# Attention stage: head sums of the queries as product columns, first normalisation on ScalarE, squared norms from variances

**Profile.** One profiled execution on the slowest core, in us unless ns is written; L12 is line 12 of the kernel. 1 busy time (PEld: TensorE's weight loads), 2 busy tenths in 40 slices (PEclk: granted clock), 3 DMA queues, 4 the chain that ended last, 5 costly groups with the idle time before them and its releaser, 6 DMA issues. The chain is left out here.

```text
span 1701.8 us, 26481 instructions
## 1 busy us (share of the span) xinstructions
PE 1189.9 (70%) x6392; PEld 936.1 (55%) x6393; DVE 1251.9 (74%) x3269; ACT 653.6 (38%) x1684; POOL 661.4 (39%) x615
## 2 busy tenths in 40 slices
PE   5589899898997700046555199999999999999000
PEld 4578788787886600035444056666766666666000
DVE  4788878888877379967664287777878777776486
ACT  3266556565664500012212034443434444444132
POOL 4253251441532000016777423333333333334496
PEclk9799999999998855566665599999999999999555
DMA  2304124044043038046663511212222121211695
GB/s 84 99 1 136 60 76 136 2 134 134 1 136 112 26 95 322 15 163 212 232 212 111 166 51 53 67 53 62 61 62 61 54 67 51 65 53 35 256 357 183
DMA packets 131234, 180.99 MB, mean 106 GB/s; under 512 B 11756, under 2 KB 109808, under 8 KB 128624
## 3 DMA queue, kind: packets, MB, share of 16 engines
q1 hardware_dynamic: 118512, 146.72, 26.8%
q0 software_dynamic: 12672, 33.71, 5.6%
HBM read 116.15 MB, written 65.28 MB: 107 GB/s over the span
## 5 line engine op out<-in xcount | busy, mean ns | idle before, releaser
L1509 PE MATMUL bank<-arena 128*128 x544 | 240.9, 596 | 0.1
L1528 PE MATMUL bank<-arena 128*128 x1088 | 240.6, 379 | 0.5 <-ACT arena L1556 0.5
L1528 PEld LDWEIGHTS bank<-arena 128*128 128x128 f32 x1088 | 204.1, 190 | 27.0 <-issue 0.7
L1464 POOL DMA_INDIRECT pair_out_scratch<-arena x136 | 137.0, 1008 | 199.3 <-ACT arena L1563 165.5
L1600 DVE TENSOR_TENSOR arena<-bank,arena 128x512 f32<-128x512 f32 x136 | 94.0, 691 | 148.3 <-PE bank L1509 148.3
L1509 PEld LDWEIGHTS bank<-arena 128*128 128x128 f32 x544 | 103.8, 191 | 117.2 <-issue 115.6
L1191 POOL DMA_INDIRECT slots_scratch<-arena x128 | 130.8, 1022 | 50.7 <-issue 40.4
L1550 ACT ACTIVATE arena<-bank 128x256 f32<-128x256 f32 x136 | 45.3, 384 | 249.6 <-PE bank L1499 249.5
L1573 ACT ACTIVATE arena<-arena 128x512 f32<-128x512 f32 x136 | 85.8, 631 | 105.6 <-DVE arena L1621 102.4
L485 PE MATMUL bank<-arena 128*128 128x256 f32 x512 | 118.3, 388 | 9.9 <-DVE arena L384 9.9
L1255 ACT ACTIVATE arena<-bank 128x512 f32<-128x512 f32 x32 | 18.2, 600 | 250.6 <-PE bank L1222 250.1
(11 more groups left out here) (255 smaller groups left out, 2784.6 us busy)
## 6 DMA issues: line engine op xcount, KB each, us to landing
arena<-slots_scratch SPq DMA_DIRECT2D x136, 129.0 KB, 2.1
arena<-x_dram SPq DMA_DIRECT2D x34, 512.0 KB, 4.5
arena<-ctx_rows_dram SPq DMA_DIRECT2D x32, 512.0 KB, 7.3
x_scratch<-arena SPq DMA_DIRECT2D x16, 1024.0 KB, 6.6
arena<-x_scratch SPq DMA_DIRECT2D x32, 512.0 KB, 7.1
arena<-pair_out_scratch SPq DMA_DIRECT2D x32, 512.0 KB, 8.5
arena<-ctx_cols_dram SPq DMA_DIRECT2D x16, 512.0 KB, 9.4
arena<-w_dram SPq DMA_DIRECT2D x16, 512.0 KB, 10.5
```

Source lines behind the costliest of these rows:

```text
L1464: pool.indirect_dma_start(out=pair_out[:, :], out_offset=bass.IndirectOffsetOnAxis(ap=dest_now[j][:, u:u + 1], axis=0), in_=y[j][:, u, :], ...
L1509: ins = pe.matmul(ps[u][:, :], xs_t[:, u, c, :], pick(w1_sb, e[u])[:, :, c, :].rearrange("p e n -> p (e n)"), start=(c == 0), stop=(c == K ...
L1528: ins = pe.matmul(ps[4 + u][:, 0:D], h_t[:, u, c, :], pick(w2_sb, e[u])[:, :, c, :].rearrange("p e n -> p (e n)"), start=(c == 0), stop=(c ...
```

**Starting point.**

- time, median of three: 1704.67 us (1702.46 to 1704.70)
- profiled execution: time / span: 1703.6 us / 1701.8 us
- attention stage (last second normalisation starts): 578.83 us
- one turn in the loop (from query evacuation to query evacuation): 211.97 to 279.32 us
- VectorE / TensorE / GpSimd / ScalarE busy over the span: 74% / 70% / 39% / 38%
- PE transposes of the first normalisation in that turn: 3.36 us from 268.89

**Task.**

```python
x = x + attn(layernorm(x))          # 16 heads of 16
def sparsity_score(Q):              # Q: (B, H, L, 16)
    l2 = norm(Q, axis=-1)
    logp = log_softmax(Q, axis=-1); prob = exp(logp)
    entropy = -sum(prob * log(prob + 1e-09), axis=-1)
    var = jnp.var(Q, axis=-1, ddof=1)
    return 0.5 * l2 + 0.3 * entropy + 0.2 * var
# the 10 queries of the highest score of each head attend, the others give zero
y = layernorm(x)                    # after the attention
D = sqrt(max(aa + bb - 2 * ctx @ y.T, 0))   # aa, bb: squared norms of the rows of ctx and of y
```

**Patch.**

- The query weights and bias get 16 more columns, each the sum of one head's 16 columns, made once by VectorE at the start. The query product is 272 columns wide; the VectorE reduction that summed the queries by head (L755) is gone, and its mean is scaled from the extra columns. The weights are loaded in two transfers.
- The first normalisation goes from VectorE (`x - mean`, times rstd) to ScalarE (`Identity` with scale rstd and bias -mean * rstd). GpSimd makes the bias. ScalarE does it ahead of the square root of the scores instead of VectorE doing it behind the top queries.
- The squared norms of the second normalisation are taken as 256 * var * rstd * rstd. GpSimd makes this in two small operations, ScalarE scales the identity matrix with it, and one matmul with a constant -128 takes the place of two with -0.5. ScalarE's squares of the transposed rows are gone.

```diff
+DQ = D + HEADS
-        q_buf = carve(G, D)
+        q_buf = carve(G, DQ)
...
+                query_sums = sem("query_sums")
+                dve.wait_ge(query_in, 48)
+                for c in range(KC):
+                    dve.tensor_reduce(w_qkv_sb[:, c, D:DQ], w_qkv_sb[:, c, 0:D].rearrange("p (h d) -> p h d", h=HEADS),
+                                      AX.X, ALU.add).then_inc(query_sums, 1)
+                dve.tensor_reduce(b_qv_sb[:, D:DQ], b_qv_sb[:, 0:D].rearrange("p (h d) -> p h d", h=HEADS),
+                                  AX.X, ALU.add).then_inc(query_sums, 1)
...
                         inverse_deviation(pool, n, moments_a, eps_a, rstd_a, norm_next)
+                        pool.wait_ge(rstd_a, n + 1)
+                        pool.tensor_tensor(product_a, norm_next[1][:, :, 0], norm_next[2], ALU.mult)\
+                            .then_inc(product_a_done, 1)
+                        pool.wait_ge(product_a_done, n + 1)
+                        apart(pool)
+                        pool.tensor_scalar(shift_a, product_a, -1.0, None, ALU.mult).then_inc(shift_a_done, 1)
...
                         inverse_deviation(pool, k, moments_b, eps_b, rstd_b)
+                        pool.wait_ge(rstd_b, k + 1)
+                        pool.tensor_tensor(spread_y, moments[:, :, 1], rstd[:, :], ALU.mult).then_inc(spread_y_done, 1)
+                        pool.wait_ge(spread_y_done, k + 1)
+                        pool.tensor_tensor(square_y, spread_y, rstd[:, :], ALU.mult).then_inc(square_y_done, 1)
...
-                        for c in range(KC):
-                            ins = pe.matmul(bank(1, b)[:, 0:P], neg_half[:, :], e_buf[:, b, c, :],
-                                            start=False, stop=(c == KC - 1))
-                        ins.then_inc(dist_psum, 1)
+                        pe.matmul(bank(1, b)[:, 0:P], neg_half_d[:, :], e_buf[:, b, 0, :],
+                                  start=False, stop=True).then_inc(dist_psum, 1)
...
-                        project_rows(f, 0, xnt_ready, q_ready, q_psum)
+                        project_rows(f, 0, DQ, xnt_ready, q_ready, q_psum)
...
+                        act.wait_ge(square_y_done, k + 1)
+                        for b in range(G):
+                            act.activation(e_buf[:, b, 0, :], ident[:, :], ACT.Copy, scale=square_y[:, b:b + 1])
                         for b in range(G):
                             act.wait_ge(ynt_psum, k * G + (b + 1))
-                            act.activation(xn_t[:, b, :, :].rearrange("p c n -> p (c n)"), bank(1, b), ACT.Copy)
-                            act.activation(e_buf[:, b, :, :].rearrange("p c n -> p (c n)"), bank(1, b),
-                                           ACT.Square).then_inc(ynt_ready, 1)
+                            act.activation(xn_t[:, b, :, :].rearrange("p c n -> p (c n)"), bank(1, b), ACT.Copy)\
+                               .then_inc(ynt_ready, 1)
+                    if n is not None:
+                        act.wait_ge(shift_a_done, n + 1)
+                        if not isinstance(n, int) or n > 0:
+                            act.wait_ge(xnt_psum, n * G)
+                        for b in range(G):
+                            act.activation(xn[:, b, :], x_in[:, b, :], ACT.Identity, bias=shift_a[:, b:b + 1],
+                                           scale=norm_next[2][:, b:b + 1]).then_inc(xn_ready, 1)
                     if f is not None:
                         act.wait_ge(l2_in_done, f + 1)
                         act.activation(l2, mean_sq, ACT.Sqrt).then_inc(l2_done, 1)
...
-                        dve.tensor_reduce(head_grid(sum_q), q, AX.X, ALU.add).then_inc(sum_q_done, 1)
-                        dve.wait_ge(sum_q_done, f + 1)
-                        dve.tensor_scalar(mean_q, sum_q, 1.0 / DK, None, ALU.mult).then_inc(mean_q_done, 1)
+                        dve.tensor_scalar(head_grid(mean_q), q_buf[:, :, D:DQ], 1.0 / DK, None, ALU.mult)\
+                           .then_inc(mean_q_done, 1)
                         dve.tensor_reduce(head_grid(max_q), q, AX.X, ALU.max).then_inc(max_q_done, 1)
...
                         top_queries(f)
-                    if n is not None:
-                        normalise(dve, n, lambda b: x_in[:, b, :], lambda b: xn[:, b, :], rstd_a, xn_ready,
-                                  norm_next)
```

More of the change, by code:

```diff
@@ L95, in decoder_layer @@
         head_of_row = sb("head_of_row", [P, HEADS])
-        neg_half = sb("neg_half", [P, P])
+        neg_half_d = sb("neg_half_d", [P, P])
         before = sb("before", [P, P], BF16)
@@ L156, in decoder_layer @@
         ctx_row = carve(G, D)
-        w_qkv_sb = carve(KC, 3 * D)
+        w_qkv_sb = carve(KC, DQ + 2 * D)
         w_o_sb = carve(KC, D)
-        b_qv_sb = carve(2 * D)
+        b_qv_sb = carve(DQ + D)
         b_k_sb = carve(KC)
         b_o_sb = carve(D)
-        sum_q = carve(P)
         max_q = carve(P)
@@ L170, in decoder_layer @@
         ctx_norm = carve(G)
+        spread_y, square_y = carve(G), carve(G)
+        product_a, shift_a = carve(G), carve(G)
         sum_pl = carve(P)
@@ L212, in decoder_layer @@
         made = sem("const_made")
-        weights_in, first_x_in = sem("attn_weights_in"), sem("first_x_in")
+        weights_in, first_x_in, query_in = sem("attn_weights_in"), sem("first_x_in"), sem("query_in")
         with nc.Block() as block:
@@ L216, in _ @@
             def _(sp):
-                sp.dma_start(w_qkv_sb, w_qkv.rearrange("(c p) n -> p c n", p=P)).then_inc(weights_in, 16)
+                for at, cols in ((0, slice(0, D)), (DQ, slice(D, 3 * D))):
+                    sp.dma_start(w_qkv_sb[:, :, at:at + cols.stop - cols.start],
+                                 w_qkv[:, cols].rearrange("(c p) n -> p c n", p=P)).then_inc(query_in, 16)
+                sp.dma_start(b_qv_sb[:, 0:D], b_qv[0:D].partition_broadcast(P)).then_inc(query_in, 16)
                 sp.dma_start(w_o_sb, w_o.rearrange("(c p) n -> p c n", p=P)).then_inc(weights_in, 16)
-                sp.dma_start(b_qv_sb, b_qv.partition_broadcast(P)).then_inc(weights_in, 16)
+                sp.dma_start(b_qv_sb[:, DQ:DQ + D], b_qv[D:2 * D].partition_broadcast(P)).then_inc(weights_in, 16)
                 sp.dma_start(b_o_sb, b_o.partition_broadcast(P)).then_inc(weights_in, 16)
@@ L223, in _ @@
                 load_group(sp, x_in, x, 0, first_x_in)
-                sp.wait_ge(weights_in, 16 * 5)
+                sp.wait_ge(weights_in, 16 * 4)
                 sp.wait_ge(first_x_in, 32)
@@ L269, in _ @@
                 step(pool.memset(ones_bf[:, :], 1.0))
-                step(pool.memset(neg_half[:, :], -0.5))
+                step(pool.memset(neg_half_d[:, :], -0.5 * D))
                 step(pool.memset(tiny[:, :], 1e-9))
@@ L308, in decoder_layer @@
         x_res_ready = sem("x_res_ready")
+        product_a_done, shift_a_done = sem("product_a_done"), sem("shift_a_done")
         xnt_psum, xnt_ready = sem("xnt_psum"), sem("xnt_ready")
@@ L313, in decoder_layer @@
         kt_psum, kt_ready = sem("kt_psum"), sem("kt_ready")
-        sum_q_done, max_q_done, mean_q_done = sem("sum_q_done"), sem("max_q_done"), sem("mean_q_done")
+        max_q_done, mean_q_done = sem("max_q_done"), sem("mean_q_done")
         centred, shifted, expd, squared = sem("centred"), sem("shifted"), sem("expd"), sem("squared")
@@ L338, in decoder_layer @@
         ynt_psum, ynt_ready = sem("ynt_psum"), sem("ynt_ready")
+        spread_y_done, square_y_done = sem("spread_y_done"), sem("square_y_done")
         norm_ready, ctx_row_loaded = sem("norm_ready", FREE), sem("ctx_row_loaded")
@@ L372, in heads, with evacuate @@
         def heads(t):
-            return t.rearrange("p g (h d) -> p g h d", h=HEADS)
+            return t[:, :, 0:D].rearrange("p g (h d) -> p g h d", h=HEADS)
         def per_head(t):
             return t.rearrange("p (g h) -> p g h", g=G).unsqueeze(3).to_broadcast([P, G, HEADS, DK])
-        def evacuate(eng, g, buf, bias, psum, done, seqs):
-            for b in seqs:
+        def evacuate(eng, g, buf, bias, psum, done, width):
+            for b in range(G):
                 eng.wait_ge(psum, g * G + (b + 1))
-                eng.tensor_tensor(buf[:, b, :], bank(0, b), bias, ALU.add).then_inc(done, 1)
+                eng.tensor_tensor(buf[:, b, :], ps[b % BANKS][:, 0:width], bias, ALU.add).then_inc(done, 1)
         with nc.Block() as block:
@@ L478, in transposes, with project_rows @@
                         ins.then_inc(done, 1)
-                def project_rows(g, column, ready, read, done):
+                def project_rows(g, column, width, ready, read, done):
                     for b in range(G):
@@ L484, in project_rows @@
                         for c in range(KC):
-                            ins = pe.matmul(bank(0, b), xn_t[:, b, c, :], w_qkv_sb[:, c, column:column + D],
+                            ins = pe.matmul(ps[b % BANKS][:, 0:width], xn_t[:, b, c, :],
```

(9 more changed lines are left out.)

**After the run.** Slower: a run takes 1.0% more time than it did.

The changed kernel takes 1722.16 us (median, 1720.92 to 1722.97), the kernel before 1703.57 us in the same comparison; the medians lie 18.6 us apart. The ratio of the comparison, which is not the quotient of the two medians, is 1.0102 with a 95% interval of 1.0088 to 1.0117, or 15 to 20 us. The span of the profiled execution is 1720.7 us against 1701.8 us.

The account below looks back on a forecast made before the run. VectorE looks full in the attention stage, but several waits are set elsewhere. Looped turns change by -0.6 to +0.6 us, six by about 0; with first group, last turn and tail the sum is near -2 us: 1704 us, range 1697 to 1711.

Parts of the forecast that it names:

- the pair of terms for this move: Moving the first normalisation: Identity passes on ScalarE add 0 to 1.2 us a turn; VectorE gains 1.6 us.
- The passes ahead of the square root: ScalarE: eight Identity passes ahead of the square root, 0.3 to 0.48 us each in sequence, add 0 to 1.2 us.
- the strongest way to a slower kernel: ScalarE passes take the full 588 ns, square root ends every score: 1.2 us a turn more, 1711 us.
- The gain from taking the first normalisation off VectorE: VectorE: 2.67 us leaves the path, but its transposes then run behind the top-query chain; estimated gain 1.6 us.
- The sum over heads: VectorE: removing 2.27 us buys almost nothing; the wait before L769 grows from 1.25 to about 3.5 us.
- The wider query product: Query product: 272 columns instead of 256, at 0.86 us a sequence, start the Exp chain about 0.25 us later.
- The small GpSimd operations: Two operations ahead of L450, together 0.7 us, hold the second normalisation; score about 1.0 us later with wider queries.
- The first group: Start of the attention stage: costs 2 us more at the start, and its scores come 3 us earlier.
- The last full turn and the tail: End of the attention stage: the last full turn costs 1 us, the tail saves about 2.5 us.

**Why the prediction was wrong.**

The forecast was 1704 us with a range of 1697 to 1711 us, and no change as the likeliest case; measured were 1722.16 us, against 1703.57 us before. The main cause is the place that the first normalisation got: in the changed kernel eight Identity passes stand on ScalarE ahead of the square root that every score waits for, and the score waits for it 1.96 to 2.55 us in each of the six looped turns, 2.35 us on average, where it did not wait before. With only these passes moved to an idle stretch of ScalarE, the kernel took 1710.63 us; with the first normalisation put back on VectorE, 1711.39 us. Either gives back about 11 of the 18.6 us. The step of the forecast that failed is the pair of terms for this move: it priced the passes at 0 to 1.2 us a turn and the relief of VectorE at 1.6 us, and they came out at 2.35 and 0.8 us.

- **The passes ahead of the square root: mechanism right, size wrong.** The forecast let eight passes of 0.3 to 0.48 us each add 0 to 1.2 us a turn and took about the middle, 0.6 us; the score was held for 2.35 us. About half of the difference is the passes' length: eight in sequence took 4.03 us, 0.49 us from one to the next, where the middle is 3.1 us. The length could have been read before: the same pass stands in the last stage of the kernel before, eight in sequence, in the timeline of ScalarE:

```profile
1606.82 4.04 ACT L1719 ACTIVATE arena<-arena 128x256 f32<-128x256 f32 x8 [31.44 <-POOL arena L1710]
```

The other half is the room: 3.84 us of passes for 1.2 us of wait leave room for 2.6 us of passes ahead of the score, and 4.03 us of passes for 2.35 us of wait left room for 1.7 us. How the forecast came to its room it does not say. As the strongest way to a slower kernel it named this same one, with passes of the full 588 ns each, but at 1711 us that was far too cheap. The Trainium skill, page "ScalarE: Activation LUTs", section "What ACT_TABLE_LOAD costs", gives an ACTIVATE 186 ns, 0.833 ns an element, and about 93 ns more for each scale or bias that is a column in memory; for 256 elements with two such columns that makes an estimate of about 585 ns for the length of one pass, and the trace agrees with 589 ns.
- **The gain from taking the first normalisation off VectorE: mechanism right, size wrong.** The forecast gave it 1.6 us of its 2.67 us, since the transposes that read it would run behind the top queries. On average 0.8 us was left: from the addition of the square root to the marking of the chosen queries a turn took 14.24 us instead of 15.06 us. The forecast's 1.6 us had left 1.1 us for the wait for these transposes. In four of the six turns they took 2.24 to 2.31 us at a granted clock of 1.00, and the pick of the second four sequences waited 1.14 to 1.21 us. In the two others they took 3.30 and 3.38 us at 0.54 to 0.61 and the wait was about 2 us; in one of these only 0.3 us of the gain was left at the start of that pick. In the kernel before the transposes take as long, 2.70 to 3.36 us, but most of it under VectorE's own normalisation. In whole kernels the gain is nothing that can be measured: with the passes moved out of the score's way the kernel took 1710.63 us, and with the normalisation left on VectorE 1711.39 us. The traced executions of the two show why: a looped turn is 0.6 us shorter without the normalisation on VectorE (67.75 and 68.37 us), but the first group is 2.6 us longer (77.23 and 74.65 us).
- **The sum over heads: right.** The forecast was that taking it off VectorE would buy almost nothing, and it bought nothing in the loop. Its 2.27 us turned into a longer wait for the product after the Exp chain, 1.25 us before and 3.57 us after; with the head sums alone the kernel took 1707.55 us, slower than before. The wider query product cost 0.42 us a turn, not 0.25 us; the forecast's own 0.86 us for 256 columns, over eight sequences with 16 columns more, would have made 0.43 us.
- **The small GpSimd operations: mechanism right, the sum by luck.** The forecast let the second normalisation on VectorE be held until GpSimd's long product behind them ends, 1.0 us later than before, and it ended 0.97 us later. The traces show the hold: of the normalisation's eight operations the first took 2.25 us before and 2.80 us after and ended 0.15 us behind that product, while the median was 0.40 us. But of this the two operations are 0.55 us, not 0.7 us, and the wider product 0.42 us, not 0.25 us: two misses that cancel. With head sums and squared norms both in and the first normalisation on VectorE the kernel took 1711.39 us, 3.8 us more than with head sums alone. No run has the squared norms alone, so what they cost by themselves is not shown.
- **The first group: wrong.** The forecast had it 1 us shorter in all, with a start 2 us later and scores that come 3 us earlier; it became 2.5 us longer. The start came 3.3 us later, and from the first queries to the addition of the square root it took 35.0 us instead of 35.1 us, so nearly none of the 3 us came; 0.7 us came back behind it. With the first normalisation on VectorE it was 0.8 us shorter than before (74.65 us), so the move costs 3.3 us there. The timeline of all engines at the start shows the first passes (L674) taking 4.04 us behind GpSimd's making of their bias (L457), where VectorE's took 2.67 us from 18.69 us on in the kernel before, and the first queries come at 27.62 us instead of 24.36 us:

```profile
19.08 0.26 POOL L457 TENSOR_SCALAR arena<-arena 128x8 f32<-128x8 f32 x1 [0.16 <-POOL arena L453]
19.37 4.04 ACT L674 ACTIVATE arena<-arena 128x256 f32<-128x256 f32 x8 [4.92 <-POOL arena L457]
...
27.62 0.44 DVE L398 TENSOR_TENSOR arena<-bank,arena 128x272 f32<-128x272 f32 x1 [11.16 <-PE bank L509]
```

- **The last full turn and the tail: wrong in the tail.** The forecast let the last full turn cost 1 us and the tail save 2.5 us; they came out as 1.3 us more and 0.3 us less. Why the tail saved so little was not followed.

So the three terms of a turn that were to cancel, +0.6 us for the passes, -1.6 us for the normalisation and +1.0 us for the rest, came out as +2.35, -0.82 and +0.97 us on average. That is 2.50 of the 2.58 us of a turn, and six turns make 15.45 us of the 19.0 us by which the stage grew.

**What to carry to other kernels.**

When work moves from a full engine to an idle one, look at what stands behind it in the new engine's order, and put it into a stretch where that engine waits: moving the same eight passes from ahead of the square root into an idle stretch gave back 11.5 us. Before counting an operation's length as a gain, ask what ran under it, since that comes to light when it goes: here the transposes that the normalisation had covered. Price the passes in sequence, by a sequence of the same operation elsewhere in the trace, as the 4.04 us for eight in the last stage. And look at more than one turn: the two waits here differ between turns by up to 0.9 us.

**What the runs showed of the hardware that was not expected.**

How fast TensorE is behind the top queries differs from turn to turn. In two of the six looped turns of the changed kernel it was nearly idle before the transposes, and they ran at a granted clock near the lower of its two levels, 1.2 and 2.4 GHz. Busy times by stretch of one of them (start and end, length, busy us and count of TensorE, weight loads, VectorE, ScalarE and GpSimd, then the granted clock, the DMA share and GB/s):

```profile
276.00:278.00 2.00, 0.18 (x1) 0.10 (x1) 1.45 (x10) 0.22 (x1) 0.00 (x0) 1.00 0.82 344
278.00:280.00 2.00, 1.69 (x11) 1.58 (x12) 1.34 (x6) 0.38 (x1) 0.00 (x0) 0.61 0.00 0
280.00:282.00 2.00, 2.00 (x12) 2.00 (x11) 0.35 (x2) 1.78 (x6) 0.00 (x0) 0.54 0.00 0
```

In the four other turns the low clock came earlier, in the distances before the transposes (0.50 to 0.55 in the stretch from 2 to 4 us behind the addition of the square root), and the transposes ran at 1.00. With only the passes moved, one turn had the same idle stretch, and yet the granted clock stayed at 1.00, in the same view:

```profile
406.00:408.00 2.00, 0.18 (x1) 0.10 (x1) 1.49 (x9) 0.02 (x1) 0.00 (x0) 1.00 0.00 0
408.00:410.00 2.00, 1.83 (x17) 1.44 (x17) 1.34 (x6) 0.83 (x4) 0.00 (x0) 1.00 0.00 0
410.00:412.00 2.00, 1.77 (x12) 1.09 (x12) 0.76 (x4) 2.00 (x7) 0.00 (x0) 1.00 0.05 8
```

The timeline of TensorE in that turn, with the 16 transposes:

```profile
408.70 2.32 PE L500 MATMUL bank<-ident,arena 128*128 128x128 f32 x16
```

The timeline of VectorE behind them, with the pick of the second four:

```profile
411.39 1.26 DVE L761 TENSOR_SCALAR arena<-bank,iota_p 128x160 f32<-128x160 f32 x4 [1.24 <-PE bank L526]
```

The 16 transposes took 2.32 us there against 3.38 us, the wait was 1.24 us against 2.04 us, and in the changed kernel's own four turns at 1.00 it was 1.14 to 1.21 us. So some 0.8 us of that wait is the clock's and the larger part is not. With the transposes split as well, the low clock lasted past them, into the products of the next turn, and turns of about 69.5 us stood beside others of 67.1 us. The Trainium skill, page "TensorE: Matmul & The Clock Gate", section "HAM oscillation — how this bites in real kernels", describes a kernel in which TensorE's waits for a DMA let the clock fall back, so that the next work starts slow. The changed kernel's 0.61 and 0.54 behind an idle stretch look alike, though the wait there is not for a DMA; the turn at 1.00 shows that such a stretch does not always do it. Which stretch of idleness brings the clock down in this kernel stays open.
